# A reordered prologue: modulation weights second on the load queue, one wide modulation product moved ahead of the first projections

## The chip, the cores and the metric

The kernel runs on one core of a Trainium2 chip. The metric is device time in microseconds (us) of one execution; three executions of the kernel before are given by their median. One further execution was profiled, and all rows below come from it. Times in rows are microseconds from the span's start.

## The reference

One transformer block with adaptive layer norm, in float32: batch 4, 256 tokens, width 256, 16 heads of 128, feed-forward width 1024.

```
mod = silu(c) @ wmod                      # c: 4 x 256, wmod: 256 x 1536 -> sa, ca, ga, sb, cb, gb
h = layernorm(x) * (1 + ca) + sa
x = x + clamp(ga) * attention(h)          # window of 64 and 16 global tokens, Wq Wk Wv Wo
h = layernorm(x) * (1 + cb) + sb
x = x + clamp(gb) * ffn(h)                # silu(gate) * up, then down
```

The change touches only the beginning: how `c`, `wmod` and `x` arrive, how the six modulation rows are made, and how the first `h` and the first query and key projections come about.

## The kernel before, in words

The work of each engine (SP issues loads, PE multiplies, ACT, DVE and POOL do the rest) is one program written out by hand, in order; semaphores join them. There is no planner. Every product of the main part is made of three float32r products of split operands (`hi` and `lo`, with hi*hi, hi*lo, lo*hi; lines 203 to 205). Heads go in eight pairs; a pair has eight turns ("units": a half of the batch, an element, a head). In each turn PE makes scores, the products of an earlier turn's probabilities with V, some projection chunks for the next unit, and transposes. The first pair (its turns 0 to 7) is written out, pairs 1 to 6 are a loop, and the last pair with the feed-forward part follows.

The prologue is all that comes before turn 0:

- SP loads `x_all`, which holds an identity matrix (128 columns), `c` (8 columns) and the eight 256-column tiles of `x`: part 0 with the identity, `c` and two tiles, part 1 with two tiles, part 2 with four. `wmod` comes in three thirds; the first holds `sa` and `ca`, thirds 1 and 2 the other rows. The order of issue is x part 0, x part 1, third 0; when part 0 has landed, the query/key weights of head 0 and head 1; when third 0 has landed, x part 2, V weights, thirds 1 and 2, the mask, output and feed-forward weights (lines 244 to 258).
- PE runs `keep_warm` (line 531): 13 products with zeros, nothing else reads them. Then `modulation_T` (line 507): 16 small products that give `sa` and `ca` transposed, four columns each. Then `transpose_rows(0, 0)` and `transpose_rows(0, 1)` (line 539) for batch elements 0 and 1, each four transposes, then three more `keep_warm` products.
- `first_chunks` (line 640) makes the query and key projections of head 0 for elements 0 and 1: 24 products of 256 columns. For an element it needs `hT_hi` (ACT, line 873), `wqk_lo` (POOL, line 368) and `hT_lo` (DVE, line 1044). Before, it does element 0 in full and then element 1: for each the products hi*hi (4), w_lo*hi (4), hi*h_lo (4).
- Chunks 2 to 5 follow (key and query of head 1, V). Chunk 2 needs the second `wqk_lo`, which POOL makes after the second `hT_lo`.
- Turn 0 has the scores of unit 0, then `modulation(1)` and `modulation(2)` (line 515), then chunk 0 of the other half. A `modulation` is a wide product in float32: the four columns of silu(c) stand as weights and 512 columns of a third of `wmod` stream past, for two halves of the contraction. Each shows as four products in the trace, eight for both. Chunk 0 there waits for the fourth `hT_lo`.
- DVE does the layer norm statistics (line 1015), `ln_rows` (line 1037), `modulate_half` (line 1061, one half of the modulated transposed rows `haff`; ACT's `modulate_left`, line 866, does the other half), `copy_modT` (lines 1051 and 1052) and the low halves. POOL makes a first guess of the reciprocal root (line 358).

Of the kernel before, what the change touches and what calls it, by code (L numbers as in the profile page):

```python
# [13 lines left out]
P = 128  # L14
KT = D // P
# [40 lines left out]
PAIR_W = 2 * 2 * KT * DH + KT * 2 * DH + 2 * D  # L56


HEAD = P + KT * B


WARM, WARM_ROWS = 13, 3


def adaln_block_kernel(nc, x, wattn, wffn, wmod, mask, out):
# [6 lines left out]
    with ctx:  # L72
        def sb(name, shape, dt=F32):
            return ctx.enter_context(nc.sbuf_tensor(name, shape, dt))
# [3 lines left out]


        x_all = sb("x_all", [P, HEAD + NT * D])  # L80
        ident, cT_row = x_all[:, 0:P], x_all[:, P:HEAD]
        x_sb = x_all[:, HEAD:HEAD + NT * D].rearrange("p (t d) -> p t d", t=NT)
        wmod_sb = sb("wmod_sb", [P, 3, KT, 2 * D])
        mask_sb = sb("mask_sb", [P, REACH + S])

        silu_c = sb("silu_c", [P, 3, KT * B])
# [120 lines left out]
        @block.sync  # L207
        def _(sp):
            def load_x(n, start, end):
                sp.dma_start(x_all[:, start:end], x[:, start:end]).then_inc(x_in[n], 16)  # L210

            def load_wmod(third):
                sp.dma_start(wmod_sb[:, third, :, :], wmod[:, third, :, :]).then_inc(wmod_in[third], 16)

            def load(pair, raw, start, width, arrived):
                sp.dma_start(raw, wattn[:, bass.ds(pair * PAIR_W + start, width)]).then_inc(arrived, 16)

            def load_qk(pair):
                load(pair, wqk_raw[:, :, :].rearrange("p a n -> p (a n)"), 0, 4 * KT * DH, wqk_in)

            def load_first_q_k(head, arrived):
                load(0, wqk_raw[:, head, :], head * 2 * KT * DH, 2 * KT * DH, arrived)

            def load_v(pair):
                load(pair, wv_raw[:, :, :].rearrange("p a n -> p (a n)"), 4 * KT * DH, 2 * KT * DH, wv_in)

            def load_o(pair):
                load(pair, wo_raw[:, :, :].rearrange("p a n -> p (a n)"), 6 * KT * DH, 2 * D, wo_in)

            def load_ffn(pair):  # L230
                sp.dma_start(wffn_raw[:, :], wffn[:, bass.ds(pair * FFN_STEP, FFN_STEP)]).then_inc(wffn_in, 16)

            def load_pair(pair):

                sp.wait_ge(wqk_split, 2 * pair)
                load_qk(pair)
                sp.wait_ge(wv_split, pair)
                load_v(pair)
                sp.wait_ge(wo_split, pair)
                load_o(pair)  # L240
                sp.wait_ge(wffn_split, FFN_PARTS * pair)
                load_ffn(pair)

            load_x(0, 0, HEAD + 2 * D)
            load_x(1, HEAD + 2 * D, HEAD + 4 * D)
            load_wmod(0)
            sp.wait_ge(x_in[0], 16)
            load_first_q_k(0, wqk_first)
            load_first_q_k(1, wqk_in)
            sp.wait_ge(wmod_in[0], 16)  # L250
            load_x(2, HEAD + 4 * D, HEAD + NT * D)
            load_v(0)
            load_wmod(1)
            load_wmod(2)
            sp.dma_start(mask_sb[:, :], mask).then_inc(mask_in, 16)
            load_o(0)
            load_ffn(0)

            load_pair(1)
            sp.wait_ge(gates_row, 2)  # L260
            for g in range(2):
                sp.dma_start(gates_dram[g], mod_rows[:, g, g, :]).then_inc(gates_out, 16)
            sp.wait_ge(gates_out, 32)
            sp.dma_start(gates_bc[:, :, :, :].rearrange("p g b d -> p (g b d)"),
                         gates_dram.rearrange("g b d -> (g b d)").partition_broadcast(P)).then_inc(gates_in, 16)
            with sp.Fori(2, PAIRS) as pair:
                load_pair(pair)

            for t in range(NT):
                sp.wait_ge(y_ready, t + 1)  # L270
                sp.dma_start(out[:, t, :], acc[:, t, :]).then_inc(y_out, 16)
            sp.wait_ge(y_out, NT * 16)
# [224 lines left out]
        def _(pe):  # L497
# [47 lines left out]
            pe.wait_ge(silu_ready, 1)  # L545
            modulation_T(bank[7])
            transpose_rows(0, 0)
            transpose_rows(0, 1)
            keep_warm(WARM_ROWS)

            def chunk(c, pair, half, i):

# [81 lines left out]
            def first_chunks():  # L634

                def products(c, b, w_part, h_part):

                    cols = slice(b * S, (b + 1) * S)
                    for k in range(KT):
                        last = pe.matmul(proj_bank[c][:, cols], wqk[w_part][:, 0, c, k, :], hT[h_part][:, k, cols],  # L640
                                         start=w_part == 0 and h_part == 0 and k == 0, stop=h_part == 1 and k == KT - 1)
                    return last

                for b in range(2):
                    pe.wait_ge(hT_hi, b + 1)
                    for c in range(2):
                        products(c, b, 0, 0)
                    if b == 0:
                        pe.wait_ge(wqk_split, 1)
                    for c in range(2):  # L650
                        products(c, b, 1, 0)
                    pe.wait_ge(hT_ready, b + 1)
                    for c in range(2):
                        last = products(c, b, 0, 1)
                        if b == 1:
                            last.then_inc(chunk_ready, 1)
# [8 lines left out]
            def pair_of_heads(pair, first_pair):  # L665
                for i in range(UNITS):
# [7 lines left out]
                        pe.wait_ge(haff_right, 3)  # L674
                    scores(n, c0, i)
                    if first_pair and i == 0:
                        modulation(1, bank[7])
                        pe.wait_ge(haff_right, B)
                        modulation(2, bank[6])
                        pe.wait_ge(hT_ready, B)  # L680
# [135 lines left out]
        def _(act):  # L816
# [58 lines left out]
            act.wait_ge(wqk_first, 16)  # L875
            round_first_qk(0)
            modulate_left(0)
            act.wait_ge(wqk_in, 16)
            round_first_qk(1)
            round_both(0)  # L880
            modulate_left(1)
            round_both(1)
            act.wait_ge(wv_in, 16)
# [119 lines left out]
        def _(dve):  # L1003
# [14 lines left out]
            def ln_variance(t0, n):  # L1018

                for t in range(t0, t0 + n):  # L1020
                    last = dve.bn_aggr(mv[:, t, :], stats[:, t, :])
                link(last)
                dve.tensor_scalar(root[:, 4, t0:t0 + n], mv[:, t0:t0 + n, 0], -1.0, None, ALU.mult)
                dve.tensor_scalar(root[:, 0, t0:t0 + n], mv[:, t0:t0 + n, 1], EPS, None, ALU.add).then_inc(var_ready, 1)

            def root_step(k, t0, n):

# [41 lines left out]
            dve.tensor_tensor(silu_c[:, 2, :], silu_c[:, 0, :], cT_row, ALU.mult).then_inc(silu_ready, 1)  # L1069
            dve.wait_ge(x_in[1], 16)  # L1070
            ln_sums(2, 2)
            ln_variance(2, 2)
            root_step(0, 0, 2)
            ln_rows(0, 0, 2)
            root_step(1, 2, 2)
            copy_modT(0, bank[7])
            ln_rows(0, 2, 2)
            modulate_half(0)
            modulate_half(1)
            h_lo(0, 0)  # L1080
            dve.wait_ge(x_in[2], 16)
            ln_sums(4, 2)
            h_lo(0, 1)
            ln_sums(6, 2)
            ln_variance(4, 4)

            def chunk_rest(c, half, i):
# [247 lines left out]
```

## Time and profile before

| what | value |
|---|---|
| median of 3 executions | 393.02 us (391.02 to 393.05) |
| the profiled execution: its time | 392.68 us |
| its span, first to last instruction | 390.9 us |
| PE busy | 380.9 us, 97% of the span |
| DVE, ACT, POOL busy | 63%, 52%, 51% |

The profiled execution has 1.78 us outside its span and lies 0.34 us under the median. PE busy counts products whose ends are modelled, so it shows that PE nearly always has something to do, not that it runs at its peak. In the rows, `PE` is TensorE, `PEld` its weight loads, `SPq` the load queue. `PEclk` is the granted TensorE clock, 1.00 for 2.4 GHz and 0.50 for 1.2 GHz.

### The profile page before, as it was taken

The page shows a single profiled execution, that of the slowest core. Times are in us where ns is not written, and L with a number is a line of the kernel's source. Part 1 is how long each engine was busy: PE and PEld are TensorE (multiplying, and loading weights), DVE is VectorE, ACT ScalarE, POOL GpSimd, SP SyncE. Part 2 cuts the span into 40 slices and gives each one's busy share as a digit, 9 for nine tenths or more (in the row PEclk, how much of TensorE's full clock was granted, in tenths as well). Part 3 has the DMA queues.
Part 4 walks back from the last instruction along what each step waited for, and adds up shares of the span by engine and source line. Part 5 has one row for each costly group of instructions (what it writes and reads, how often), then busy time and mean ns, then how long its engine had stood idle before and what let it go on. Part 6 is the DMA issues. An engine that isn't in the chain of part 4 may idle for free.

```text
span 390.9 us, 8423 instructions
## 1 busy us (share of the span) xinstructions
PE 380.9 (97%) x2744; PEld 353.0 (90%) x2744; DVE 247.7 (63%) x750; ACT 204.8 (52%) x548; POOL 198.5 (51%) x314
## 2 busy tenths in 40 slices
PE   8999999999999999999999999999998799999996
PEld 6869999989999999999999999999997799999886
DVE  5756666666666666666666666666768867362623
ACT  2556555555555555655555555555555735542420
POOL 2437874554366346435653554366479647422430
PEclk9899999999999999999999999999999999999999
DMA  6800106011210300030103001200100000000001
GB/s 235 293 1 1 29 3 223 8 29 30 92 27 0 112 9 27 0 121 0 27 0 121 0 27 21 99 27 0 40 2 1 2 3 0 2 29 0 28 2 54
DMA packets 7091, 16.80 MB, mean 43 GB/s; under 512 B 792, under 2 KB 1952, under 8 KB 6944
## 3 DMA queue, kind: packets, MB, share of 16 engines
q1 hardware_dynamic: 7072, 16.56, 12.8%
q8 instruction: 11, 0.18, 0.2%
q14 instruction: 8, 0.07, 0.1%
HBM read 15.50 MB, written 1.06 MB: 42 GB/s over the span
## 4 chain that ended last, share of the span: by engine, by line
PE 87%; POOL 6%; DVE 3%; ACT 2%; issue 2%; POOLq 0%; DVEq 0%; ACTq 0%
PE bank L203 25%; PE bank L204 25%; PE bank L205 25%; PE bank L531 2%; PE bank L597 2%; PE bank L600 2%; PE bank L598 2%; POOL acc L387 1%; POOL qkT_lo L484 1%; POOL x_all L388 1%; PE bank L599 1%; PE bank L640 1%; PE bank L515 1%; DVE wmod_sb L1251 1%; PE bank L539 1%
## 5 line engine op out<-in xcount | busy, mean ns | idle before, releaser
L902 ACT ACTIVATE prob<-prob,nmax 128x176 f32<-128x176 f32 (+1 forms) x128 | 59.9, 469 | 83.1 <-DVE nmax L1108 83.1
L311 POOL TENSOR_TENSOR prob<-prob,rinv 128x176 f32<-128x176 f32 x64 | 30.7, 480 | 117.2 <-DVE rinv L1116 117.2
L1122 DVE TENSOR_TENSOR pT_lo<-bank,pT_hi 128x432 fp32r<-128x432 f32 x64 | 38.9, 607 | 29.0 <-ACT pT_hi L908 28.8
L203 PE MATMUL bank<-hT_hi,wqk_hi 128*128 128x512 f32 x124 | 51.7, 417 | 0.0
L1096 DVE TENSOR_TENSOR qkT_lo<-bank,qkT_hi 128x512 fp32r<-128x512 f32 x64 | 43.7, 684 | 9.4 <-ACT qkT_hi L895 9.4
L205 PE MATMUL bank<-hT_hi,wqk_lo 128*128 128x512 f32 x124 | 48.6, 392 | 0.0
L204 PE MATMUL bank<-hT_lo,wqk_hi 128*128 128x512 f32 x124 | 48.5, 391 | 0.0
L908 ACT ACTIVATE pT_hi<-bank 128x432 fp32r<-128x432 f32 x64 | 33.9, 530 | 22.9 <-PE bank L600 22.9
L895 ACT ACTIVATE qkT_hi<-bank 128x512 fp32r<-128x512 f32 x64 | 38.0, 596 | 11.1 <-PE bank L205 8.3
L1108 DVE CUSTOM_DVE_ANT_0 prob<-bank,mask_sb 128x176 f32<-128x176 f32 (+1 forms) x128 | 43.6, 378 | 0.3
L1116 DVE RECIPROCAL rinv<-rsum 128x2 f32<-128x2 f32 x64 | 10.6, 166 | 45.3 <-ACT prob L902 45.2
L203 PE MATMUL bank<-wo_hi,oT_hi 128*128 128x256 f32 x128 | 38.4, 300 | 0.1
L203 PE MATMUL bank<-wv_hi,hT_hi 128*128 128x256 f32 x128 | 37.9, 296 | 0.0
L205 PE MATMUL bank<-wv_hi,hT_lo 128*128 128x256 f32 x128 | 36.2, 283 | 0.0
L204 PE MATMUL bank<-wv_lo,hT_hi 128*128 128x256 f32 x128 | 36.2, 283 | 0.0
L205 PE MATMUL bank<-wo_hi,oT_lo 128*128 128x256 f32 x128 | 35.9, 281 | 0.0
L204 PE MATMUL bank<-wo_lo,oT_hi 128*128 128x256 f32 x128 | 35.9, 280 | 0.0
L203 PE MATMUL bank<-qkT_hi 128*128 128x176 f32 (+1 forms) x128 | 35.8, 279 | 0.0
L205 PE MATMUL bank<-pT_hi,v_lo 128*128 128x256 f32 (+1 forms) x128 | 35.6, 278 | 0.0
L204 PE MATMUL bank<-qkT_lo,qkT_hi 128*128 128x176 f32 (+1 forms) x128 | 35.6, 278 | 0.0
L204 PE MATMUL bank<-pT_lo,v_hi 128*128 128x256 f32 (+1 forms) x128 | 35.6, 278 | 0.0
L205 PE MATMUL bank<-qkT_hi,qkT_lo 128*128 128x176 f32 (+1 forms) x128 | 35.4, 277 | 0.0
(143 smaller groups left out, 1191.6 us busy)
## 6 DMA issues: line engine op xcount, KB each, us to landing
wqk_raw<-in_wattn SPq DMA_DIRECT2D x7, 512.0 KB, 4.2
wffn_raw<-in_wffn SPq DMA_DIRECT2D x8, 384.0 KB, 3.2
wv_raw<-in_wattn SPq DMA_DIRECT2D x8, 256.0 KB, 4.4
wo_raw<-in_wattn SPq DMA_DIRECT2D x8, 256.0 KB, 2.7
wmod_sb<-in_wmod SPq DMA_DIRECT2D x3, 512.0 KB, 5.3
gates_bc<-gates_scratch SPq DMA_DIRECT2D x1, 1024.0 KB, 4.6
out<-acc SPq DMA_DIRECT2D x8, 128.0 KB, 1.9
wqk_raw<-in_wattn SPq DMA_DIRECT2D x2, 256.0 KB, 3.6
```

The source lines that it names most:

```text
L203: pe.matmul(psum, a_hi, b_hi, start=first, stop=False)
L204: pe.matmul(psum, a_hi, b_lo, start=False, stop=False)
L205: return pe.matmul(psum, a_lo, b_hi, start=False, stop=last)
L311: pool.tensor_tensor(prob[:, r, 0, 0:REACH], prob[:, r, 0, 0:REACH], rinv[:, r, 0:1].broadcast_to([P, REACH]), ALU.mult)
L531: pe.matmul(bank[0][:, :], pT[0][:, 0, 0:P], pT[0][:, :, :].rearrange("p a b -> p (a b)"), start=True, stop=True)
L895: act.activation(dst, ps[:, :], ACT.Copy).then_inc(chunk_hi, 1)
L902: act.activation(p, p, ACT.Exp, bias=nmax[:, i % 2, t:t + 1], scale=-1.0, accum_out=rsum[:, i % 2, t:t + 1]).then_inc(exp_done, 1)
L908: act.activation(pT[0][:, :, :].rearrange("p a b -> p (a b)")[:, 0:S + REACH], pT_bank[:, 0:S + REACH], ACT.Copy).then_inc(pT_hi, 1)
L1096: dve.tensor_tensor(lo, ps[:, :], f(hi), ALU.subtract).then_inc(chunk_lo, 1)
L1108: dve.tensor_tensor_reduce(out=prob[:, i % 2, t, 0:width], in0=score_bank[i % 2][:, t * S:t * S + width], in1=mask_sb[:, t * REACH:t * REA ...
L1116: dve.reciprocal(rinv[:, i % 2, :], rsum[:, i % 2, :]).then_inc(rinv_ready, 1)
L1122: dve.tensor_tensor(lo, pT_bank[:, 0:S + REACH], f(hi), ALU.subtract).then_inc(pT_lo, 1)
```

## The change

- The identity moves from the front of `x_all` to the front of a new tile `wmod_all`, with the thirds of `wmod` behind it. x part 0 shrinks by 64 KB, the load of third 0 grows by 64 KB.
- SP issues x part 0, third 0, x part 1; then it waits until ACT has the exponential of `c` (`exp_c`), loads head 0's query/key weights, waits for x part 1, loads head 1's; when third 0 has landed it loads third 1, x part 2, V weights and third 2.
- PE makes 10 `keep_warm` products in place of 13 and none of the later three. `modulation(1)` moves from turn 0 to the place after `transpose_rows(0, 0)`, with a wait for `modT_ready` (it writes the bank that `copy_modT` reads). `transpose_rows(0, 1)` moves into `first_chunks`, behind the first four products. In `first_chunks` the hi*hi and w_lo*hi products of both elements now come first, then the hi*h_lo products of both.
- ACT rounds `h` of element 0 before head 1's weights. DVE takes the first root step and `ln_rows` of element 0 ahead of the variance of element 1, `copy_modT` and `modulate_half(0)` ahead of element 1's root step and rows, and the statistics of tiles 4 to 7 in one piece behind both low halves.

```diff
--- before.py
+++ after.py
@@ -56,10 +56,11 @@
 PAIR_W = 2 * 2 * KT * DH + KT * 2 * DH + 2 * D
 
 
-HEAD = P + KT * B
-
-
-WARM, WARM_ROWS = 13, 3
+HEAD = KT * B
+THIRD = KT * 2 * D
+
+
+WARM = 10
 
 
 def adaln_block_kernel(nc, x, wattn, wffn, wmod, mask, out):
@@ -78,9 +79,11 @@
 
 
         x_all = sb("x_all", [P, HEAD + NT * D])
-        ident, cT_row = x_all[:, 0:P], x_all[:, P:HEAD]
+        cT_row = x_all[:, 0:HEAD]
         x_sb = x_all[:, HEAD:HEAD + NT * D].rearrange("p (t d) -> p t d", t=NT)
-        wmod_sb = sb("wmod_sb", [P, 3, KT, 2 * D])
+        wmod_all = sb("wmod_all", [P, P + 3 * THIRD])
+        ident = wmod_all[:, 0:P]
+        wmod_sb = wmod_all[:, P:P + 3 * THIRD].rearrange("p (t k n) -> p t k n", t=3, k=KT)
         mask_sb = sb("mask_sb", [P, REACH + S])
 
         silu_c = sb("silu_c", [P, 3, KT * B])
@@ -210,7 +213,8 @@
                 sp.dma_start(x_all[:, start:end], x[:, start:end]).then_inc(x_in[n], 16)
 
             def load_wmod(third):
-                sp.dma_start(wmod_sb[:, third, :, :], wmod[:, third, :, :]).then_inc(wmod_in[third], 16)
+                start, end = (P if third else 0) + third * THIRD, P + (third + 1) * THIRD
+                sp.dma_start(wmod_all[:, start:end], wmod[:, start:end]).then_inc(wmod_in[third], 16)
 
             def load(pair, raw, start, width, arrived):
                 sp.dma_start(raw, wattn[:, bass.ds(pair * PAIR_W + start, width)]).then_inc(arrived, 16)
@@ -242,15 +246,16 @@
                 load_ffn(pair)
 
             load_x(0, 0, HEAD + 2 * D)
+            load_wmod(0)
             load_x(1, HEAD + 2 * D, HEAD + 4 * D)
-            load_wmod(0)
-            sp.wait_ge(x_in[0], 16)
+            sp.wait_ge(exp_c, 2)
             load_first_q_k(0, wqk_first)
+            sp.wait_ge(x_in[1], 16)
             load_first_q_k(1, wqk_in)
             sp.wait_ge(wmod_in[0], 16)
+            load_wmod(1)
             load_x(2, HEAD + 4 * D, HEAD + NT * D)
             load_v(0)
-            load_wmod(1)
             load_wmod(2)
             sp.dma_start(mask_sb[:, :], mask).then_inc(mask_in, 16)
             load_o(0)
@@ -545,8 +550,8 @@
             pe.wait_ge(silu_ready, 1)
             modulation_T(bank[7])
             transpose_rows(0, 0)
-            transpose_rows(0, 1)
-            keep_warm(WARM_ROWS)
+            pe.wait_ge(modT_ready, 1)
+            modulation(1, bank[7])
 
             def chunk(c, pair, half, i):
 
@@ -638,7 +643,8 @@
                     cols = slice(b * S, (b + 1) * S)
                     for k in range(KT):
                         last = pe.matmul(proj_bank[c][:, cols], wqk[w_part][:, 0, c, k, :], hT[h_part][:, k, cols],
-                                         start=w_part == 0 and h_part == 0 and k == 0, stop=h_part == 1 and k == KT - 1)
+                                         start=b == 0 and w_part == 0 and h_part == 0 and k == 0,
+                                         stop=b == 1 and h_part == 1 and k == KT - 1)
                     return last
 
                 for b in range(2):
@@ -646,9 +652,11 @@
                     for c in range(2):
                         products(c, b, 0, 0)
                     if b == 0:
+                        transpose_rows(0, 1)
                         pe.wait_ge(wqk_split, 1)
                     for c in range(2):
                         products(c, b, 1, 0)
+                for b in range(2):
                     pe.wait_ge(hT_ready, b + 1)
                     for c in range(2):
                         last = products(c, b, 0, 1)
@@ -674,7 +682,6 @@
                         pe.wait_ge(haff_right, 3)
                     scores(n, c0, i)
                     if first_pair and i == 0:
-                        modulation(1, bank[7])
                         pe.wait_ge(haff_right, B)
                         modulation(2, bank[6])
                         pe.wait_ge(hT_ready, B)
@@ -875,9 +882,9 @@
             act.wait_ge(wqk_first, 16)
             round_first_qk(0)
             modulate_left(0)
+            round_both(0)
             act.wait_ge(wqk_in, 16)
             round_first_qk(1)
-            round_both(0)
             modulate_left(1)
             round_both(1)
             act.wait_ge(wv_in, 16)
@@ -1020,8 +1027,8 @@
                 for t in range(t0, t0 + n):
                     last = dve.bn_aggr(mv[:, t, :], stats[:, t, :])
                 link(last)
+                dve.tensor_scalar(root[:, 0, t0:t0 + n], mv[:, t0:t0 + n, 1], EPS, None, ALU.add).then_inc(var_ready, 1)
                 dve.tensor_scalar(root[:, 4, t0:t0 + n], mv[:, t0:t0 + n, 0], -1.0, None, ALU.mult)
-                dve.tensor_scalar(root[:, 0, t0:t0 + n], mv[:, t0:t0 + n, 1], EPS, None, ALU.add).then_inc(var_ready, 1)
 
             def root_step(k, t0, n):
 
@@ -1069,19 +1076,18 @@
             dve.tensor_tensor(silu_c[:, 2, :], silu_c[:, 0, :], cT_row, ALU.mult).then_inc(silu_ready, 1)
             dve.wait_ge(x_in[1], 16)
             ln_sums(2, 2)
-            ln_variance(2, 2)
             root_step(0, 0, 2)
             ln_rows(0, 0, 2)
+            ln_variance(2, 2)
+            copy_modT(0, bank[7])
+            modulate_half(0)
             root_step(1, 2, 2)
-            copy_modT(0, bank[7])
             ln_rows(0, 2, 2)
-            modulate_half(0)
             modulate_half(1)
             h_lo(0, 0)
+            h_lo(0, 1)
             dve.wait_ge(x_in[2], 16)
-            ln_sums(4, 2)
-            h_lo(0, 1)
-            ln_sums(6, 2)
+            ln_sums(4, 4)
             ln_variance(4, 4)
 
             def chunk_rest(c, half, i):
@@ -1307,8 +1313,9 @@
     order = _np.array(token_order())
     x = a["attn_hidden_states"][:, order, :].reshape(NT, P, D).transpose(1, 0, 2).reshape(P, -1)
     cT = by_partition(a["c"].T).reshape(P, -1)
-    x = _np.concatenate([_np.eye(P, dtype=_np.float32), cT, x], axis=1)
-    wmod = by_partition(a["wmod"]).reshape(P, KT, 3, 2 * D).transpose(0, 2, 1, 3)
+    x = _np.concatenate([cT, x], axis=1)
+    wmod = by_partition(a["wmod"]).reshape(P, KT, 3, 2 * D).transpose(0, 2, 1, 3).reshape(P, -1)
+    wmod = _np.concatenate([_np.eye(P, dtype=_np.float32), wmod], axis=1)
 
 
     q, k = order[:, None], order[None, :]
```

## Rows read from the trace of the kernel before

**Rows 1.** The page: busy time and share of PE and the others.

```profile
PE 380.9 (97%) x2744; PEld 353.0 (90%) x2744; DVE 247.7 (63%) x750; ACT 204.8 (52%) x548; POOL 198.5 (51%) x314
```

**Rows 2.** The waits of PE in 0 to 60 us (total, times, longest).

```profile
PE bank L539 <- DVE acc L1037: 0.6, 1, 0.6
```

**Rows 3.** The chain that ended last, 0 to 16 us: start, length, what.

```profile
1.31 5.79 PE bank L531 x13
7.10 1.70 PE bank L507 x16
...
9.83 0.77 PE bank L539 x4
10.60 1.28 PE bank L531 x3
11.88 3.70 PE bank L640 x24
15.59 0.23 PE bank L203
```

**Rows 4.** Stretches: length, busy time of each engine (instructions), PEclk, DMA share, GB/s.

```profile
6.83:10.24 3.41, 2.85 (x25) 2.58 (x25) 2.63 (x12) 1.49 (x3) 0.88 (x2) 1.00 0.79 261
10.24:13.65 3.41, 3.41 (x16) 3.12 (x15) 2.90 (x7) 2.35 (x5) 1.22 (x2) 0.50 0.94 355
```

**Rows 5.** Two stretches of line 640 alone: PE, PEld, PEclk, DMA share, GB/s.

```profile
11.68:13.60 1.92, 1.92 (x9) 1.92 (x9) 0.50 0.94 361
13.60:15.42 1.82, 1.82 (x16) 1.78 (x15) 0.98 0.90 354
```

**Rows 6.** The chain that ended last, around turn 0.

```profile
22.84 3.53 PE bank L515 x8
```

**Rows 7.** Instructions in order of time, around turn 0, DVE (start, length).

```profile
22.25 0.54 DVE L1061 TENSOR_SCALAR haff<-bank,modT 128x256 f32<-128x256 f32 x1 [0.40 <-issue]
...
24.02 0.76 DVE L1044 TENSOR_TENSOR hT_lo<-haff,hT_hi 128x512 fp32r<-128x512 f32 x1
```

**Rows 8.** SP in order of time: its load issues (start, length).

```profile
0.73 0.87 SPq L210 DMA_DIRECT2D x_all<-in_x  x2
1.66 0.42 SPq L213 DMA_DIRECT2D wmod_sb<-in_wmod  x1
3.70 0.81 SPq L216 DMA_DIRECT2D wqk_raw<-in_wattn  x2
6.51 0.33 SPq L210 DMA_DIRECT2D x_all<-in_x  x1
```

**Rows 9.** Loads issued in 1.5 to 3 us: KB each, us from issue to landing.

```profile
wmod_sb<-in_wmod SPq DMA_DIRECT2D x1, 512.0 KB, 4.8
x_all<-in_x SPq DMA_DIRECT2D x1, 256.0 KB, 3.2
```

**Rows 10.** Loads issued in 6 to 7 us: KB each, us from issue to landing.

```profile
x_all<-in_x SPq DMA_DIRECT2D x1, 512.0 KB, 3.9
```

**Rows 11.** A stretch in which loads run without a break, columns as in rows 4.

```profile
2.50:4.50 2.00, 2.00 (x7) 1.54 (x6) 0.76 (x3) 0.42 (x2) 0.00 (x0) 1.00 1.02 373
```

**Rows 12.** Instructions in order of time, prologue, DVE, ACT and POOL.

```profile
3.95 0.21 ACT L820 ACTIVATE silu_c<-silu_c 128x8 f32<-128x8 f32 x1
...
5.24 0.74 DVE L1015 BATCH_NORM_STATS2 stats<-x_all 128x6 f32<-128x256 f32 x2
...
7.06 0.74 DVE L1037 TENSOR_SCALAR acc<-x_all,root 128x256 f32<-128x256 f32 x2
...
10.88 0.55 ACT L866 ACTIVATE haff<-bank,modT 128x256 f32<-128x256 f32 x1
...
11.47 0.63 ACT L873 ACTIVATE hT_hi<-haff 128x512 fp32r<-128x512 f32 x1
...
12.55 0.69 DVE L1044 TENSOR_TENSOR hT_lo<-haff,hT_hi 128x512 fp32r<-128x512 f32 x1
...
13.32 1.29 POOL L368 TENSOR_TENSOR wqk_lo<-wqk_raw,wqk_hi 128x512 fp32r<-128x512 f32 x1 [2.19 <-DVE hT_lo L1044]
```

## The prediction

> **What bounds the kernel now.** First I read the page: PE is busy for 97% of the span [rows 1], so a change pays by what it takes from PE's sequence or adds to it. Then the waits of PE in the first 60 us: apart from the wait for the first zeros there is one, 0.6 us, for the normalised rows ahead of the second group of transposes [rows 2]. In the chain of waits nearly every piece from 1.31 us on is PE's own [rows 3]. So in the prologue PE is full, but partly with filler, and the question is how fast it runs. The windows answer it: from 6.83 to 10.24 us PE counts as busy for 2.85 of 3.41 us, yet what it does are 16 products of four columns and eight transposes; in the next stretch the granted clock is 0.50 [rows 4], the lower of the two levels (1.2 GHz). The reader can check that in prices: the three later fillers of 512 columns take 1.28 us, 0.43 each, where a product of 512 columns behind them takes 0.23 [rows 3]. The thirteen first fillers, 5.79 us, are 0.45 each: they too run at the low level. And products of 256 columns start every 0.21 us before 13.60 (9 in 1.92) and about every 0.12 us behind it (16 in 1.82) [rows 5].
>
> So the first projections start at 11.88 on the chain, pay the low level until about 13.6, and chunk 2 starts at 15.59 [rows 3]. That is the mark against which I count the new prologue. The main part behind it moves with PE.
>
> **Turn 0: what the removed product gives back.** Eight wide products take 3.53 us there, 0.44 each, from 22.84 [rows 6]. Four go: 1.77. Not all of it arrives, because the removed work also covers something. The product that stays writes a bank that DVE reads until 22.25 + 0.54 = 22.79 [rows 7], so it can start where the first one started. It then ends at 24.6. Chunk 0 behind it needs the fourth low half, ready at 24.02 + 0.76 = 24.78 [rows 7]. So chunk 0 can start at about 24.83 instead of 22.84 + 3.53 = 26.37. **Gain: 1.54 us**, between 1.4 and 1.77. This part is the surest.
>
> **When the operands of the moved product are there.** Before, x part 0, x part 1 and third 0 (324 + 256 + 512 = 1,092 KB) were queued first, and third 0 landed at 1.66 + 4.8 = 6.5 us [rows 8, 9]. The new order has the same 1,092 KB in the first three loads (64 KB of identity change sides), but x part 1 is last of them: it lands at about 6.5 in place of about 1.2 + 3.2 = 4.4 (its issue is the second of the pair that begins at 0.73). By the rate of an unbroken stretch, 373 GB/s [rows 11], 524 thousand bytes more ahead of it cost 1.4 us, so 5.8 is the early bound. Third 0 gains: 256 KB less ahead, 0.7 us, so 5.8 and not 6.5.
>
> Third 1 is issued behind the wait for x part 1 and one load, head 1's weights. Queued behind that wait on SP are head 1's weights, third 1, x part 2 and V. Before, x part 2 (512 KB) was issued at 6.51 after a like wait and needed 3.9 us [rows 8, 10]. Third 1 has 256 KB directly ahead and an issue of 0.4: from 5.8 or 6.5 that makes 10.1 to 10.9. The early bound: 768 KB at 373 GB/s is 2.1 us, with 1.4 for issue and start, 9.3. Middle: **10.1**. The wait of head 0's weights for the exponential of c ends at 3.95 + 0.21 = 4.2 instead of 3.70 [rows 8, 12]; they queue behind x part 1's data anyway, so I cost it at nothing, at most 0.5 us on ACT, which waits for rows at that point.
>
> **The chain to the moved product.** Ten fillers of 0.45 from 1.31 end at 5.8, as third 0 lands. The 16 small products took 1.70 at the full level [rows 3]; at the low one no row shows them, bounds 1.70 and 3.40. They end at 7.5 or 9.2. On DVE the pieces from the statistics of x part 1 (5.24) to the rows of element 0 (7.06 + 0.74 = 7.80) took 2.56 [rows 12]; less the variance moved behind, about 2.1, so the rows are there at 7.9 to 8.6. Four transposes follow (0.77 at the clock change [rows 3]). So PE is ready at 8.7, or at about 10.1 at the low level. Either way third 1 sets the start or ties: the wide product starts at 10.1, bounds 9.3 and 10.9.
>
> Its price is the disputed number. At the full level it is four times 0.44, 1.77. At the low level no row shows it; a 512-column product goes from 0.23 to 0.43 [rows 3], so between 1.86 and 2 times, 3.3 to 3.5. I take 3.4. The reason: before, the clock fell behind small products and transposes [rows 4]; now PE has from 5.8 to 10.1 nothing but those and waits, and three fillers fewer ahead of them. The Trainium skill, TensorE: Matmul & The Clock Gate, Part 4, says that transposes don't count as busy for the clock; the stretch that begins at 10.24 agrees, at 0.50 behind eight of them. By that page the sum is as I take it; were transposes to count, it would be that of the first rival. Start 10.1, **end 13.5**.
>
> **From there to chunk 2.** At the full level, counted from the end of the wide product: four products 0.48; four transposes 0.44; 0.1 to land; ACT's half of `haff` 0.55 and its rounding 0.63 with gaps [rows 12], 2.3. The four w_lo products of element 0 fit into this, so PE idles about 0.9 us: the new wait, because the transposes of element 1 now stand behind the wide product. Eight products, 0.96: 3.25. The second low half (0.69 [rows 12]) is ready at 3.0, so the last eight follow: 4.2. POOL's second `wqk_lo`, 1.29 behind that low half [rows 12], is ready at 4.35, so chunk 2 starts at **4.4**. DVE's statistics of four tiles now stand between the second low half and chunk 0's rest; up to 0.2 for chunk 3.
>
> **The sum.** Chunk 2 starts at 13.5 + 4.4 = 17.9 instead of 15.59: 2.3 us lost. Turn 0 gives back 1.54. Net +0.8 on the profiled execution's own 392.68: **393.5 us**. That execution lies 0.34 under the median of 393.02, so against the median it is +0.5 us, 0.1%. Half a per cent, 1.97 us, is about what a measurement of this kernel can tell from no change. The smaller edits (flags of `first_chunks`, the swap of two small DVE instructions, the identity's place) I cost at nothing: they add no instruction.
>
> **Rivals.**
> 1. The clock stays at or comes back to the full level before the wide product. For it: the three executions before spread over 2 us (391.02 to 393.05) with no change in work, and the clock's turning points, whose cost is of that size, may fall elsewhere in other executions. Against: the gap of small work is longer than before. Then the wide product ends at 10.1 + 1.77 = 11.9, chunk 2 starts at 16.3, net -0.8: 391.9; with third 1 at 9.3, 391.1, and with 10.9, 392.7. Faster by over 0.5% only at the early end.
> 2. The other side: the low level lasts through the first projections. Third 1 lands at 10.9, the product ends at 14.3, and the idle 0.9 us and the transposes keep the clock down. 24 products at 0.21 instead of 0.12 and transposes at twice 0.11 make of the 4.4 about 6.5: chunk 2 at 20.8, net +3.7, 396.4; with the clock back half way, 395.3. It decides (394.98, net +2.3) once chunk 2 starts later than about 19.4. For it: the low level did last to about 13.6 behind a start at 10.2 [rows 4, 5]. Against: the wide product is dense, as the fillers were, and the clock rose behind those.
> 3. The moved product is hidden at no cost and turn 0 gives nothing back, since something else comes due there (probabilities of unit 0). Then 393.5 + 1.5 = 395.0. Against: no wait of PE on probabilities in the first 60 us [rows 2].
>
> **How the numbers follow.** Forecast (low level for the wide product, full behind it) 0.5, its own range 392.7 to 394.6 from third 1 at 9.3 to 10.9 and the price 3.3 to 3.5. Rival 1: 0.32. Rival 2: 0.13. Rival 3: 0.05. The range 391.0 to 395.3 takes in rival 1 and the nearer half of rival 2. Faster by over 0.5% (under 391.05): a bit under half of rival 1, 0.14. Slower (over 394.98): most of rival 2 and half of 3, 0.13. Within: 0.73.
>
> **What would show it.** Right: four wide products on line 515 between about 10 and 13.5 at 0.82 to 0.88 each with a granted clock of 0.50, a PE wait for the load of third 1 ahead of them, a PE wait of about 0.9 us for `hT_hi` inside line 640, chunk 2 near 17.9, and turn 0 shorter by 1.5. Wrong: wide products at 0.44 (rival 1), products of line 640 at 0.21 to the end (rival 2), or a new wait of PE in turns 0 to 2 (rival 3). The prediction fails most easily by the landing time of third 1 and by where the clock turns.

## The result: 1% slower, and the profile after

The changed kernel takes 395.79 us (median of 4, 395.62 to 396.11) against 392.02 for the kernel before beside it; the ratio is 1.0102, interval 1.0078 to 1.0127. The prediction was 393.5 with a range to 395.3. The profiled execution takes 395.85, its span is 3.2 us longer than that of [rows 1]'s execution. That one took 392.68, 0.66 above the median of 392.02, so against medians the loss is 3.8.

The page, first lines: PE has as much to do as in [rows 1], in a longer span.

```profile
span 394.1 us, 8411 instructions
## 1 busy us (share of the span) xinstructions
PE 380.6 (97%) x2738; PEld 350.1 (89%) x2738; DVE 247.9 (63%) x750; ACT 204.9 (52%) x548; POOL 198.6 (50%) x314
```

The chain that ended last, 0 to 32 us (start, length, what). In [rows 3] it was PE's own nearly throughout; now it goes over loads, ACT and DVE.

```profile
1.66 5.08 DMA x_all<-in_x
...
7.12 3.92 DMA wmod_all<-in_wmod
...
11.18 3.57 PE bank L520 x4
14.74 0.74 PE bank L645 x4
15.48 0.45 PE bank L544 x4
...
16.03 0.56 DVE haff L1068
...
16.67 0.64 ACT hT_hi L880
...
17.33 0.69 DVE hT_lo L1051
18.02 1.33 DVE stats L1022 x4
...
19.79 0.89 DVE root L1030
...
20.74 0.60 DVE qkT_lo L1102
...
21.39 0.50 PE bank L206
```

PE does not appear from 15.9 to 21.4. The same in PE's waits, 0 to 31 us (total, times, longest), where [rows 2] had one of 0.6 us:

```profile
PE bank L520 <- DMA wmod_all<-in_wmod: 1.1, 1, 1.1
PE bank L512 <- DVE silu_c L1076: 1.0, 1, 1.0
PE bank L645 <- ACT hT_hi L880: 1.0, 1, 1.0
PE bank L544 <- DVE acc L1044: 0.4, 1, 0.4
PE bank L206 <- DVE qkT_lo L1102: 0.3, 1, 0.3
```

Two stretches, columns as in [rows 4]. The granted clock is 0.50 through the last small products, the transposes and the wide product, and 1.00 for nearly all of line 645:

```profile
8.00:14.83 6.83, 5.31 (x13) 1.69 (x12) 3.02 (x15) 2.13 (x4) 1.96 (x2) 0.50 0.98 314
14.83:19.45 4.62, 3.66 (x28) 3.33 (x29) 3.23 (x8) 1.83 (x4) 1.35 (x2) 1.00 0.43 170
```

In order of time: SP's late loads of head weights, the 16 small products, chunk 2, the wide product left in turn 0, and chunk 0 behind it.

```profile
5.20 1.88 SPq L220 DMA_DIRECT2D wqk_raw<-in_wattn  x2
...
6.40 2.14 PE L512 MATMUL bank<-silu_c,wmod_all 128*128 128x4 f32 x16 [1.01 <-DVE silu_c L1076]
...
19.45 0.50 PE L206 MATMUL bank<-hT_hi,wqk_hi 128*128 128x512 f32 x1
...
27.48 1.88 PE L520 MATMUL bank<-wmod_all,silu_c 128*4 128x512 f32 x4
...
29.49 0.50 PE L206 MATMUL bank<-hT_hi,wqk_hi 128*128 128x512 f32 x1
```

And the load of x part 0 (KB, us from issue to landing), issued at 0.73 as before. It is smaller than before and lands at 4.7. In the kernel before DVE started on it at 3.71 (second fence).

```profile
x_all<-in_x SPq DMA_DIRECT2D x1, 260.0 KB, 4.0
```

```profile
3.71 0.75 DVE L1015 BATCH_NORM_STATS2 stats<-x_all 128x6 f32<-128x256 f32 x2 [3.71 <-DMA x_all<-in_x]
```

### The profile page after: what moved, and what is told of

Same layout as the page of the kernel before. It is cut to its first block, busy times and chain, and to the rows that moved or that the text cites. A ratio compares the mean times of both kernels' runs of the same rounds, so it can differ in the third digit from the quotient of the medians.

```text
span 394.1 us, 8411 instructions
## 1 busy us (share of the span) xinstructions
PE 380.6 (97%) x2738; PEld 350.1 (89%) x2738; DVE 247.9 (63%) x750; ACT 204.9 (52%) x548; POOL 198.6 (50%) x314
## 4 chain that ended last, share of the span: by engine, by line
PE 83%; POOL 5%; DVE 5%; DMA 2%; issue 2%; ACT 2%; POOLq 0%; SPq 0%; DVEq 0%; ACTq 0%
PE bank L206 25%; PE bank L207 25%; PE bank L208 25%; PE bank L602 2%; PE bank L605 2%; PE bank L603 2%; DMA x_all<-in_x 1%; POOL acc L392 1%; DMA wmod_all<-in_wmod 1%; POOL x_all L393 1%; PE bank L604 1%; PE bank L520 1%; DVE wmod_all L1257 1%; POOL qkT_lo L489 1%; PE bank L544 1%
```

## The experiments

All medians in us, each beside its own runs of the kernel before (391.8 to 392.3); the ratio is to these. It is an estimate with an interval, and not the quotient of the two medians: the two can part by 0.7 us (identity back: 3.3 us over the kernel before by the medians, 2.5 by the ratio), so a difference of that size between two rows is not shown. Each trace is of one execution, whose time can lie anywhere among those of its row; where that matters, it is said.

| what was run | median | ratio, interval |
|---|---|---|
| the change | 395.79 | 1.0102 (1.0078 to 1.0127) |
| change, wide product back in turn 0 | 395.74 | 1.0081 (1.0053 to 1.0109) |
| change, first loads in old order | 395.32 | 1.0079 (1.0055 to 1.0103) |
| change, identity back in x_all | 395.26 | 1.0065 (1.0040 to 1.0090) |
| change, both of these | 395.53 | 1.0093 (1.0077 to 1.0110) |
| change, DVE's old order (ACT's new) | 396.17 | 1.0104 (1.0087 to 1.0120) |
| change, statistics early | 395.37 | 1.0079 (1.0049 to 1.0110) |
| change, transposes inside the wide product | 394.88 | 1.0060 (1.0041 to 1.0079) |
| change, clock kept by fillers | 394.41 | 1.0063 (1.0040 to 1.0086) |
| change, DVE (not ACT) and first_chunks old | 394.13 | 1.0042 (1.0026 to 1.0057) |
| change, three mends | 392.61 | 1.0006 (0.9989 to 1.0022) |
| before + new first_chunks | 394.71 | 1.0081 (1.0053 to 1.0109) |
| before + new loads | 394.29 | 1.0065 (1.0040 to 1.0090) |
| before + new order on DVE and ACT | 394.33 | 1.0051 (1.0031 to 1.0071) |
| before + 10 fillers | 393.49 | 1.0051 (1.0033 to 1.0069) |
| before + moved wide product | 392.46 | 1.0004 (0.9988 to 1.0020) |
| the same + 10 fillers | 392.96 | 1.0004 (0.9985 to 1.0022) |
| before + wide product, clock kept (a) | 391.69 | 0.9994 (0.9976 to 1.0012) |
| before + wide product, clock kept (b) | 391.61 | 0.9996 (0.9977 to 1.0016) |

**The wide product put back.**

```diff
-            pe.wait_ge(modT_ready, 1)
-            modulation(1, bank[7])
...
+                        modulation(1, bank[7])
                         pe.wait_ge(haff_right, B)
```

> The changed kernel with modulation(1) back in turn 0; loads, fillers and the order of all other work stay changed. Theory A (the loss is a chain on PE: the wide product waits for third 1, runs at the low clock level for 3.6 us, then PE idles 1 us for element 1's rows, and DVE's statistics hold up chunk 3; turn 0 gives 1.5 us back): the first projections start near 11.5 instead of 14.7, but element 1's rows (ready at 11.9 in the changed kernel) and the low level then set the pace; chunk 2 starts at 17.4 to 18.1 instead of 19.5, turn 0 takes 1.5 back, so 395.3 to 395.9 us, about the changed kernel. Rival L (the loads' new order and sizes are the loss, whatever PE does): no faster than the changed kernel either, with x part 0 again at 4.7. Naive reading (the wide product ahead costs its 3.6 us): 393.7 or less.

395.74: the same as the change within the intervals. Without the part that the change is named for, the loss stays. A stretch of PE in this run (length, PE, PEclk, DMA share, GB/s) and its wait inside the first projections show what takes its place:

```profile
11.68:19.01 7.33, 6.91 (x29) 0.50 0.82 273
...
PE bank L643 <- ACT hT_hi L879: 1.9, 2, 1.4
```

The projections start at 11.68, as early as in [rows 5], and the next chunk only at 18.8, later than the 17.4 to 18.1 expected: waits for `hT_hi`, and the low clock throughout.

**First loads in the old order.**

```diff
-            load_wmod(0)
             load_x(1, HEAD + 2 * D, HEAD + 4 * D)
-            sp.wait_ge(exp_c, 2)
+            load_wmod(0)
+            sp.wait_ge(x_in[0], 16)
             load_first_q_k(0, wqk_first)
-            sp.wait_ge(x_in[1], 16)
             load_first_q_k(1, wqk_in)
```

> The changed kernel with the first five loads in the old order and with the old waits (x part 0, x part 1, third 0, then head 0's and head 1's weights behind x part 0); the identity stays with third 0, third 1 stays ahead of x part 2. Theory A: third 1 lands near 10.2 instead of 11.0, so the wide product starts 0.8 earlier and all behind it moves by that: 394.9 to 395.2. Rival L (loads): x part 0 and 1 land at 3.7 and 4.4 again and at least two thirds of the loss go: 393.6 or less.

395.32, a little above theory A's range. x part 0 stays late:

```profile
x_all<-in_x SPq DMA_DIRECT2D x1, 260.0 KB, 3.8
```

**Transposes between the halves of the wide product.**

```diff
-            modulation(1, bank[7])
+            pe.wait_ge(wmod_in[1], 16)
+            pe.matmul(bank[7][0:B, :], sc[:, 0, :], wmod_sb[:, 1, 0, :], start=True, stop=False)
+            transpose_rows(0, 1)
+            pe.matmul(bank[7][0:B, :], sc[:, 1, :], wmod_sb[:, 1, 1, :], start=False, stop=True).then_inc(mod_psum, 1)
...
-                        transpose_rows(0, 1)
```

> The changed kernel with element 1's transposes put between the two halves of the wide product instead of behind the first four projections. Theory A: element 1's rows are modulated during the second half, PE's idle of 1 us inside line 645 goes, low halves and statistics come earlier, chunk 3 no longer waits: 1.2 to 1.6 us less, 394.2 to 394.6. Rival L: as the changed kernel within 0.3 us, since operands are late all the same. Rival C (only the clock level of the wide product counts): as the changed kernel within 0.4.

394.88, 0.9 less, where theory A expected 1.2 to 1.6; rival C would have left it within 0.4. The wait inside the projections is gone from the trace, but this is the trace of the slowest of the ten executions, 395.73, as long as the change. In it the 16 small products took 3.58 us, against 2.14 in the change, each half of the wide product took 1.87 (about 0.9 for one product, the price of the low level), and chunk 2 stood at 19.86:

```profile
6.54 3.58 PE L512 MATMUL bank<-silu_c,wmod_all 128*128 128x4 f32 x16 [0.60 <-DVE silu_c L1078]
...
14.47 1.87 PE L557 MATMUL bank<-wmod_all,silu_c 128*4 128x512 f32 x2
...
19.86 0.40 PE L206 MATMUL bank<-hT_hi,wqk_hi 128*128 128x512 f32 x1
```

So the trace shows that the wait can go, and not that its going is what the median gained.

**Statistics early.**

```diff
+            dve.wait_ge(x_in[2], 16)
+            ln_sums(4, 4)
             modulate_half(1)
             h_lo(0, 0)
             h_lo(0, 1)
-            dve.wait_ge(x_in[2], 16)
-            ln_sums(4, 4)
```

> The changed kernel with DVE's statistics of tiles 4 to 7 ahead of modulate_half(1), where DVE sits idle (11.9 to 16.0). Theory A: chunk 0's rest comes 1.3 us earlier, chunk 3's wait of 0.4 us goes: 395.3 to 395.5. Rivals L and C: no change, 395.6 to 395.9; a loss if x part 2 (13.7) lands later than element 1's transposes.

395.37, as theory A has it; by itself this difference to the change lies within the intervals.

**Parts of the change alone in the kernel before.** First `first_chunks` with element 1's transposes inside (the hunk at line 643 of the diff ahead, fillers kept).

> The kernel before with one part of the change: first_chunks in the new order, element 1's transposes behind the first four projections (all fillers stay). The wide product put back changed next to nothing, so theory B: the loss lies in the other parts of the prologue, and this is one of the two big ones: element 1's rows are modulated only behind the first projections, PE idles about 1 us and the clock stays low longer. 1.0 to 2.0 us over the kernel before, 393.2 to 394.3. Rival L (the loads are the loss): no change, 391.9 to 392.6.

394.71, 2.9 over the kernel before beside it, more than expected. PE waits twice on `hT_hi`, where the kernel before had no such wait. (The profiled execution took 393.50, the least of the five.)

```profile
PE bank L639 <- ACT hT_hi L875: 2.0, 2, 1.1
```

**Fillers alone.**

```diff
-WARM, WARM_ROWS = 13, 3
+WARM, WARM_ROWS = 10, 0
```

> The kernel before with 10 fillers first and none later, nothing else changed. Theory B: the first projections start 0.7 us earlier but more of the 24 run at the low level: 0.3 to 1.2 us over the kernel before. Rival C (the clock level of the prologue is the loss): 2 us or more over it. Rival L: no change.

393.49, 1.7 over, between theory B and rival C. The nine executions spread from 392.31 to 395.27. The profiled one is the one at 392.31, and in it chunk 2 stands at 14.80, earlier than the 15.42 of the kernel before; so no trace shows where the median's 1.7 goes.

**Loads alone** (layout, order, SP's waits).

> The kernel before with the new loads alone (identity with third 0, x part 0 then third 0 then x part 1, the two new waits of SP, third 1 ahead of x part 2). x part 1 lands near 6.7 instead of 4.4 and DVE's old order has its statistics ahead of element 0's rows, so these come 1.7 us later. Theory B: 1.2 to 2.0 us over the kernel before, 393.4 to 394.3, since this order of DVE suffers most from it. Rival L: the whole loss, 395.3 or more.

394.29, 2.5 over, at the upper end of what was expected. DVE gets to x part 1 at 6.77 and to element 0's rows at 8.60; in [rows 12] it was 5.24 and 7.06.

```profile
6.77 0.75 DVE L1020 BATCH_NORM_STATS2 stats<-x_all 128x6 f32<-128x256 f32 x2 [0.40 <-DMA x_all<-in_x]
...
8.60 0.74 DVE L1042 TENSOR_SCALAR acc<-x_all,root 128x256 f32<-128x256 f32 x2
```

**Clock kept.** The change with more fillers first, between the small products, and where PE waits for third 1:

```diff
-WARM = 10
+WARM = 13
...
                     for m in range(KT):
+                        if q or m:
+                            keep_warm(2)
...
+            keep_warm(5)
             pe.wait_ge(modT_ready, 1)
             modulation(1, bank[7])
```

> The changed kernel with 13 fillers first, two more between each two groups of the small products, and five behind element 0's transposes, where PE waits for third 1. Rival C (the clock level is the loss): the wide product runs at 0.43 each and the projections at the full level, 393.3 or less. Theory B: the wide product at the full level ends 1.3 to 1.8 us earlier, but element 1's wait and the late loads stay: 394.0 to 394.6. If the clock falls all the same: 395.5 to 396.2.

394.41, 1.4 less than the change, and its four executions lie within 0.14 us. The wide product ran at the full level (columns: length, PE, PEclk, DMA share, GB/s):

```profile
5.70:11.40 5.70, 5.70 (x35) 1.00 0.84 249
11.40:18.00 6.60, 5.64 (x34) 1.00 0.84 287
```

So the clock ahead of the projections is about a third of the loss, and not the loss.

**Identity back in x_all**, everything else of the change kept.

```diff
-HEAD = KT * B
+HEAD = P + KT * B
...
-        cT_row = x_all[:, 0:HEAD]
+        ident, cT_row = x_all[:, 0:P], x_all[:, P:HEAD]
```

> The changed kernel with the identity back at the front of x_all: the order of loads and everything else stay changed, x part 0 is 324 KB in rows of 2592 bytes again instead of 260 KB in rows of 2080. So far x part 0 landed at 4.5 to 4.9 in every kernel with the new layout, in the old order of loads too, and at 3.7 in every kernel with the old one. Theory D (the layout is what delays part 0): it lands near 3.7 again, the small products start earlier, x part 1 and third 1 land up to 1 us earlier: 394.6 to 395.2. Rival O (third 0 behind it on the queue delays it): it lands at 4.6 to 4.9 again, 395.6 to 396.0.

x part 0 needs 2.9 us again, with third 0 right behind it as in the change: theory D. The layout, not the queue's order, delayed it. On the chain, x part 1 lands at 6.12 instead of 6.74, third 1 is issued at 6.50 instead of 7.12, and the wide product starts 0.8 earlier:

```profile
x_all<-in_x SPq DMA_DIRECT2D x1, 324.0 KB, 2.9
```

```profile
1.66 4.46 DMA x_all<-in_x
...
6.50 3.74 DMA wmod_all<-in_wmod
...
10.38 3.57 PE bank L519 x4
```

The median, 395.26, lies just above theory D's range. In the profiled execution the clock came back only at 16.1, so chunk 2 stood at 19.50, no earlier than in the change.

**Order on DVE and ACT alone.**

```diff
-            ln_variance(2, 2)
             root_step(0, 0, 2)
             ln_rows(0, 0, 2)
+            ln_variance(2, 2)
+            copy_modT(0, bank[7])
+            modulate_half(0)
             root_step(1, 2, 2)
-            copy_modT(0, bank[7])
             ln_rows(0, 2, 2)
-            modulate_half(0)
```

> The kernel before with the new order on DVE and ACT alone. Theory B: element 0's h comes up to 0.6 us earlier, element 1's rows later, the statistics of four tiles stand in one piece ahead of chunk 0's rest: 0.3 to 1.2 us over the kernel before. If this order were good by itself: 391.3 or less.

394.33, 2.4 over, twice what was expected. `modulate_half(0)` waits for PE's transposes, and element 1's root step and rows stand behind it on DVE; PE waits for them in turn. The 0.6 of [rows 2] becomes:

```profile
PE bank L539 <- DVE acc L1037: 1.9, 1, 1.9
```

**Three mends at once**: identity back, fillers as in the run that kept the clock, transposes between the halves.

> The changed kernel with three mends at once: identity back in x_all, the clock fillers of the run that kept the clock, and element 1's transposes between the halves of the wide product. Theory B with D: the single gains (up to 1.0, 1.4 and 0.9) add up but overlap in the wait for third 1: 392.4 to 393.4. If a cause not yet named holds the rest: 394.0 or more.

392.61, 0.6 over by the medians, and the ratio cannot be told from 1: these three together give back the loss to within 0.9 us, the upper end of the interval, where one at a time gave 0.5, 1.4 and 0.9.

**DVE's old order in the changed kernel.**

> The changed kernel with the order of the kernel before on DVE. Theory B2 (the parts hide one another: each makes element 1's h late, and PE is held by the wide product and the late transposes anyway): only the split statistics ahead of chunk 0's rest count, 395.2 to 395.6. Rival S (the parts add up): the 2.3 us that this order cost in the kernel before come back, 393.7 or less.

396.17: nothing back, where the new order on DVE and ACT alone had cost 2.4 (ACT's order stays new here). That is against rival S, and a little worse than theory B2.

**All first loads as before in the changed kernel.**

> The changed kernel with layout, order and waits of the first five loads as before; third 1 stays ahead of x part 2. Theory B2: third 1 sets the start of the wide product and lands near 10.4 as in the two kernels that undid one of the two, so the same 0.5 us once and not twice: 394.9 to 395.4. Rival S: 2.5 us back, 393.4 or less.

395.53, just above theory B2's range: the new loads cost 2.5 alone, and undone they give back nearly nothing. In the profiled execution the wide product started at 10.98 and waited for no load, for another reason than theory B2's: the 16 small products took 3.55 us, and PE itself came late to it.

```profile
6.55 3.55 PE L510 MATMUL bank<-silu_c,wmod_all 128*128 128x4 f32 x16 [0.60 <-DMA wmod_all<-in_wmod]
...
10.98 3.36 PE L518 MATMUL bank<-wmod_all,silu_c 128*4 128x512 f32 x4
```

**DVE and first_chunks both old in the changed kernel.**

> The changed kernel with two parts undone together: the order on DVE, and on PE element 1's transposes ahead of the wide product with first_chunks in its old order. Loads, fillers and the wide product stay changed. Theory B2: element 1's h is made under the wide product, PE has no wait inside line 640's successor, and the statistics no longer stand in a row ahead of chunk 0's rest: chunk 2 near 18.0 to 18.5, 394.0 to 394.7, where the order on DVE alone gave nothing. If the two hide nothing: 395.5 or more.

394.13: 1.7 back for the two, nothing for DVE's order alone. `first_chunks` undone alone was not run, so the 1.7 cannot be divided between the two. In this run the wide product still costs 3.6 us at the low level, but no wait follows, and chunk 2 stands 0.9 us earlier than in the change, chunk 3 without a wait:

```profile
11.76 3.58 PE L520 MATMUL bank<-wmod_all,silu_c 128*4 128x512 f32 x4
...
18.59 0.40 PE L206 MATMUL bank<-hT_hi,wqk_hi 128*128 128x512 f32 x1
```

**The moved product alone** in the kernel before.

```diff
+            load_wmod(1)
             load_x(2, HEAD + 4 * D, HEAD + NT * D)
             load_v(0)
-            load_wmod(1)
...
-            keep_warm(WARM_ROWS)
+            pe.wait_ge(modT_ready, 1)
+            modulation(1, bank[7])
```

> The kernel before with the moved wide product alone: third 1 ahead of x part 2 and modulation(1) in place of the three later fillers. Theory B2: at the low level in most executions, 3.4 us against 1.3 us of filler, less the 1.5 us of turn 0: 0.2 to 1.0 us over the kernel before, 392.2 to 393.0. Rival W (the moved product is the loss): 3 us over it.

392.46, ratio 1.0004: neutral, against rival W's 3 us. The product takes the fillers' place at 10.44; chunk 2 comes 0.9 later than in the kernel before, turn 0 gives 1.5 back.

```profile
10.44 2.99 PE L515 MATMUL bank<-wmod_sb,silu_c 128*4 128x512 f32 x4
13.36 0.74 PE L641 MATMUL bank<-hT_hi,wqk_hi 128*128 128x256 f32 x4
...
16.33 0.40 PE L203 MATMUL bank<-hT_hi,wqk_hi 128*128 128x512 f32 x1
```

**The same with 10 fillers.**

> The kernel before with the moved wide product, third 1 ahead of x part 2, 10 fillers first and none later; loads otherwise, layout, first_chunks, DVE and ACT as before. Theory B2: the clock is at the low level more often than with 13 fillers, the wide product at 3.4 us: 392.6 to 393.8, up to 1.5 over the kernel before. If the fillers count for nothing there: 392.0 to 392.5.

392.96, 0.9 over by the medians and inside theory B2's range, but the ratio is 1.0004: what the missing fillers cost here, if anything, is not told from nothing, within about 0.2%.

**Two attempts at a version that beats both**: the moved product alone, with a filler between each two groups of the small products, (a) with two fillers ahead of the wide product and (b) without.

> The kernel before with three edits: third 1 loaded ahead of x part 2, one filler between each two groups of the small products, and the wide product in place of the three later fillers (behind two fillers). Loads of the first five, layout, first_chunks, DVE and ACT are those of the kernel before. Theory B: moving the wide product is neutral to good when it replaces filler, the clock is kept and no operand comes later: it ends near 12.2, chunk 2 starts near 15.2 as before, turn 0 gives 1.5 us: 390.4 to 391.4, faster than the kernel before by 0.5 to 1.5. If the clock falls: 392.0 to 393.0.

> The kernel before with third 1 ahead of x part 2, one filler between each two groups of the small products, and the wide product in place of the three later fillers, without the two fillers ahead of it. Theory B2: the wide product starts at 11.0 and not 11.4, chunk 2 near 15.8: 391.0 to 391.5, faster than the kernel before by 0.4 to 1.0. If the two fillers had kept the clock: 392.5 or more.

391.69 and 391.61 against 391.97 and 392.01: both missed the range hoped for, and neither differs from the kernel before beyond its interval. Two of the ten executions of (a) and three of (b) took over 393, so these fillers did not steady the time. In the profiled execution of (b) the wide product runs at the full level and PE has no gap (length, PE, PEclk, DMA share, GB/s):

```profile
10.85:16.00 5.15, 5.15 (x31) 1.00 0.76 287
```

## Why the prediction was wrong

**What held.** The wide product ran at the low level, 3.57 against 3.4 taken, which is against rival 1. Turn 0 gave back what was priced: chunk 4 starts at 22.89 instead of 18.25, 4.6 later, and chunk 0 behind the wide product of turn 0 at 29.49 instead of 26.30, 3.2 later, so 1.45 came back against 1.54 predicted. 3.2 is also the whole difference of the spans; nothing behind it adds. That is against rival 3. The wait for `hT_hi` inside line 645 is 1.0, predicted 0.9. Chunk 4 and chunk 0 in the kernel before, then chunk 4 in the change:

```profile
18.25 0.28 PE L203 MATMUL bank<-wv_hi,hT_hi 128*128 128x256 f32 x1
...
26.30 0.50 PE L203 MATMUL bank<-hT_hi,wqk_hi 128*128 128x512 f32 x1
```

```profile
22.89 0.28 PE L206 MATMUL bank<-wv_hi,hT_hi 128*128 128x256 f32 x1
```

**The terms that were too small**, on the profiled execution:

- "Middle: 10.1" for third 1: the product started at 11.18, beyond even the late bound of 10.9. This is the largest term, 1.1 us. The middle was worked out from x part 1 at 5.8, which the prediction itself called the early bound; x part 1 landed at 6.74, behind 6.5 too. Issue and landing of third 1 behind it (7.12, then 3.92) were priced rightly. What made x part 1 late is in good part "the identity's place", which the prediction cost at nothing since it adds no instruction: with it x part 0 landed a microsecond later, and with the identity put back the product started at 10.38, so 0.8 of the 1.1. (SP's wait for the exponential ended at 5.2 instead of 4.2 for the same reason, but third 1 did not wait for that.)
- The wide product, 3.57 for 3.4: 0.2.
- "Chunk 2 starts at 4.4" behind the wide product: at 19.45 in order of time, 4.7 behind its end at 14.75. The mark on the chain, 15.59, is 15.42 in order of time, so the term is 4.9 on the prediction's scale: 0.5.
- "Up to 0.2 for chunk 3", left out of the sum: DVE's statistics, 1.33, and a short operation that took 0.89, stood ahead of chunk 0's rest, and chunk 3 started at 21.39, about 0.6 later against chunk 2 than before.

With the 0.1 that turn 0 gave back less, together 2.4 to 2.5, which is the gap between 393.5 and 395.85. The prediction's own range comes to 392.6 to 394.4 by its terms, a little below the one it states; the result lies beyond either.

**The step that failed** is that the other parts of the change were priced only along one chain, through the wide product: the place of the identity at nothing, the loads' order by the early bound, fillers, order on DVE and `first_chunks` as hidden by the chain or as costing what little they add to it. The runs show the contrary: the wide product moved alone is neutral (1.0004), and put back it gives nothing beyond the intervals. Each of the four other parts alone costs 1.7 to 2.9 us. They add up to 9.4, the change costs 3.8; even the lower ends of their four intervals add up to 6.2, and the upper end of the change's is 5.0. So they hide one another. How they do is argued, and only in part tested: in the traces each acts on when element 1's h is ready, or on the clock at which PE then runs. With the transposes late, DVE's order undone alone gives nothing; undone with `first_chunks` it gives 1.7. What the trace shows as the price of the wide product is, by the trace of the run that put it back, time in which the projections would have waited or run at the low level anyway.

**Rival 2** had the sign and the size, but not the place: it let the projections run at the low level, and in the profile they ran at the full one for nearly all of their length. That level did cost: 1.4 us by the fillers' run, ahead of the projections.

**What stays open.** How much of the parts' single prices is clock and how much is waiting: the run with fewer fillers alone spread over 3 us, so the clock's turning points may move them by as much as the parts do. How much of the 1.7 is `first_chunks` alone. Why the smaller x part 0 takes longer: its rows became shorter and the distance between rows in memory did too (8224 bytes instead of 8736), and the two were not separated.

## What to carry to other kernels

Price every part of a reordering by itself against the kernel before, not along the new chain: a wait that the new chain hides is still a loss once the chain's longest piece is made short. An edit that adds no instruction can still cost: here a new layout made a load land 1 us later. When work is moved into a prologue, look first at what else moved to make room for it. An in-order engine that is given an operation which waits for PE, ahead of the operands that PE waits for next, makes both wait: in the run of DVE's and ACT's order alone, PE's wait went from 0.6 to 1.9 us.

## What the runs showed of the hardware

- x part 0 with rows of 2080 bytes (260 KB) took 3.8 to 4.2 us to land in nine kernels, with rows of 2592 bytes (324 KB) 2.9 to 3.1 in eleven, with x part 1 or third 0 behind it on the queue in either case. Fewer bytes were later.
- The clock turned at another place in each profile, also behind the same work: in eleven of them PE starts with the same ten fillers, and the first rise that the trace records came at 4.2 to 6.3 us in nine (4.6 in the change) and only at 14.0 and 17.7 in two. The executions of 13 of the 19 kernels in the table spread by 1.1 to 3.1 us. In the run that kept the clock it was 0.14 us over four, but in the three mends, with the same fillers, 1.4 over ten.
- The printed granted clock is 1.00 also ahead of the first recorded turn. The first fillers of the kernel before are 0.45 each there [rows 3], the price of the low level, and the 16 small products that took 3.55 and 3.58 us in two runs above, against 2.14 in the change, stand ahead of the first recorded turn too. The price of a known product is the safer reading.
